# A transformer layer in one kernel: the transposed input kept in one buffer, its next block loaded late

### What does this kernel compute?

```python
q, k, v = split_heads(x @ wq + bq), split_heads(x @ wk + bk), split_heads(x @ wv + bv)
scores = jnp.einsum('bhqd,bhkd->bhqk', q, k) * scaling + attn_bias[:, None, :, :]
attn = jax.nn.softmax(scores, axis=-1)
ctx = jnp.einsum('bhij,bhjd->bhid', attn, v).transpose(0, 2, 1, 3).reshape(b, n, d)
y = _rmsnorm(x + ctx @ wo + bo, alpha1, gamma1)
ff = jax.nn.silu(y @ w1 + b1) @ w2 + b2
y = _rmsnorm(y + ff, alpha2, gamma2)
out = _layernorm(x + y)
```

### Which lines change?

The second set of xt buffers goes. The three pieces of the next block's x transposed are loaded once the projections of all pairs of the block are done (step 8 now), split by GpSimd in steps 10, 11 and 12, and used from step 13 on. The number of parts in each step follows. The stores of the previous block's third and fourth tile now stand behind these loads in the queue.

```diff
-    XT_AT = (1, 3, 7)
+    XT_AT = (10, 11, 12)
-    PARTS = (3, 3, 0, 3, 1, 2, 1, 2, 1, 2, 1, 1, 1, 1, 1, 1)
+    PARTS = (3, 3, 0, 3, 1, 2, 2, 2, 2, 0, 0, 0, 0, 2, 2, 2)
...
-        for n in range(2):
-            xt_h.append(put(f"xt_h{n}", [P, KT, TB], F32R))
-            xt_raw.append(put(f"xt_raw{n}", [P, KT, TB], at=cursor[0]))
-            xt_l.append(put(f"xt_l{n}", [P, KT, TB], F32R))
+        xt_h = put("xt_h", [P, KT, TB], F32R)
+        xt_raw = put("xt_raw", [P, KT, TB], at=cursor[0])
+        xt_l = put("xt_l", [P, KT, TB], F32R)
...
+            def next_xt(i):
+                sp.wait_ge(proj_done, i * PROJ + PROJ)
+                for k in range(KT):
+                    load_xt(i + 1, k)
-                if more:
-                    sp.wait_ge(proj_done, i * PROJ if tail else QK0)
-                    for k in range(KT):
-                        if tail:
-                            sp.wait_ge(xt_done, (i - 1) * KT + k + 1)
-                        load_xt(i + 1, 1 - odd, k)
...
                     for t in range(NT):
+                        if t == 2 and more:
+                            next_xt(i)
                         sp.wait_ge(out_done, j * NT + t + 1)
                         sp.dma_start(outf[bass.ds(j * TB + t * P, P), :], x1[:, t, :]).then_inc(out_dma[t], 16)
                 else:
                     for c in range(EARLY, NCHUNK):
+                        if c == NCHUNK - 4:
+                            next_xt(i)
                         load_chunk(c)
...
-                    sp.wait_ge(proj_done, i * PROJ)
+                    sp.wait_ge(proj_done, i * PROJ + PROJ)
                     for t in range(2):
                         load_x(xg_last[:, t, :], i, t + 2, xg_last_in[t])
```

More of the change, by code:

```diff
@@ L111, in resnorm_kernel @@
         nadj = put("nadj", [P, NT, N])
-        xt_h, xt_l, xt_raw = [], [], []
-        over_xt0 = cursor[0]
-        for n in range(2):
-            xt_h.append(put(f"xt_h{n}", [P, KT, TB], F32R))
-            xt_raw.append(put(f"xt_raw{n}", [P, KT, TB], at=cursor[0]))
-            xt_l.append(put(f"xt_l{n}", [P, KT, TB], F32R))
-        xg_last = put("xg_last", [P, 2, D], at=over_xt0)
+        over_xt = cursor[0]
+        xt_h = put("xt_h", [P, KT, TB], F32R)
+        xt_raw = put("xt_raw", [P, KT, TB], at=cursor[0])
+        xt_l = put("xt_l", [P, KT, TB], F32R)
+        xg_last = put("xg_last", [P, 2, D], at=over_xt)
         over_x1 = cursor[0]
@@ L348, in load_chunk, with load_xt @@
                                  ).then_inc(w_in[c], 16)
-            def load_xt(i, odd, k):
-                sp.dma_start(xt_raw[odd][:, k, :], x_t[k * P:(k + 1) * P, bass.ds(i * TB, TB)])\
+            def load_xt(i, k):
+                sp.dma_start(xt_raw[:, k, :], x_t[k * P:(k + 1) * P, bass.ds(i * TB, TB)])\
                     .then_inc(xt_in[k], 16)
@@ L358, in load_x, with loads_and_stores @@
                 sp.dma_start(dst, xf[bass.ds(i * TB + t * P, P), :]).then_inc(arrived, 16)
-            def loads_and_stores(i, odd, tail=True, more=True):
-                if more:
-                    sp.wait_ge(proj_done, i * PROJ if tail else QK0)
-                    for k in range(KT):
-                        if tail:
-                            sp.wait_ge(xt_done, (i - 1) * KT + k + 1)
-                        load_xt(i + 1, 1 - odd, k)
+            def next_xt(i):
+                sp.wait_ge(proj_done, i * PROJ + PROJ)
+                for k in range(KT):
+                    load_xt(i + 1, k)
+            def loads_and_stores(i, tail=True, more=True):
                 if tail:
@@ L405, in load_pair_bias @@
                     sp.dma_start(tile[64 * a:64 * a + DH, :], src[a], allow_slow_non_contiguous=True).then_inc(arrived, 16)
-            load_xt(0, 0, 0)
+            load_xt(0, 0)
             load_chunk(0)
-            load_xt(0, 0, 1)
+            load_xt(0, 1)
             load_chunk(1)
-            load_xt(0, 0, 2)
+            load_xt(0, 2)
             sp.wait_ge(zero_done, 1)
@@ L423, in _ @@
             load_adj(0)
-            loads_and_stores(0, 0, tail=False)
+            loads_and_stores(0, tail=False)
             with sp.Fori(1, NBLK - 2, 2) as i:
-                loads_and_stores(i, 1)
-                loads_and_stores(i + 1, 0)
-            loads_and_stores(NBLK - 1, 1, more=False)
+                loads_and_stores(i)
+                loads_and_stores(i + 1)
+            loads_and_stores(NBLK - 1, more=False)
             j = NBLK - 1
@@ L439, in _, with split_xt @@
         def _(pool):
-            def split_xt(i, odd, k):
+            def split_xt(i, k):
                 pool.wait_ge(xt_in[k], i * 16 + 16)
                 pool.sem_inc(pool_past, 1)
-                raw, high, low = xt_raw[odd][:, k, :], xt_h[odd][:, k, :], xt_l[odd][:, k, :]
+                raw, high, low = xt_raw[:, k, :], xt_h[:, k, :], xt_l[:, k, :]
                 pool.tensor_scalar(high, raw, 1.0, 0.0, ALU.mult, ALU.add).then_inc(xt_hi, 1)
@@ L451, in first_split @@
                 pool.wait_ge(xt_in[k], 16)
-                pool.tensor_scalar(xt_h[0][:, k, :], xt_raw[0][:, k, :], 1.0, 0.0, ALU.mult, ALU.add)\
+                pool.tensor_scalar(xt_h[:, k, :], xt_raw[:, k, :], 1.0, 0.0, ALU.mult, ALU.add)\
                     .then_inc(first_hi[k], 1)
                 pool.wait_ge(first_hi[k], 1)
-                pool.tensor_tensor(xt_l[0][:, k, :], xt_raw[0][:, k, :], xt_h[0][:, k, :].bitcast(F32), ALU.subtract)\
+                pool.tensor_tensor(xt_l[:, k, :], xt_raw[:, k, :], xt_h[:, k, :].bitcast(F32), ALU.subtract)\
                     .then_inc(first_lo[k], 1)
@@ L530, in tail_step, with work @@
                     add_xg(j, s - 2)
-            def work(i, odd, tail=True, more=True):
+            def work(i, tail=True, more=True):
                 for s in range(STEPS):
@@ L540, in work @@
                         if more and s == XT_AT[k]:
-                            split_xt(i + 1, 1 - odd, k)
+                            split_xt(i + 1, k)
                 for t in range(NT):
@@ L570, in _ @@
             negate_adj(0)
-            work(0, 0, tail=False)
+            work(0, tail=False)
             with pool.Fori(1, NBLK - 2, 2) as i:
-                work(i, 1)
-                work(i + 1, 0)
-            work(NBLK - 1, 1, more=False)
+                work(i)
+                work(i + 1)
+            work(NBLK - 1, more=False)
             for s in range(TAIL):
@@ L718, in _ @@
                     act.wait_ge(xt_in[1], 16)
-                    act.activation(xt_h[0][:, 1, :], xt_raw[0][:, 1, :], ACT.Copy).then_inc(first_hi[1], 1)
+                    act.activation(xt_h[:, 1, :], xt_raw[:, 1, :], ACT.Copy).then_inc(first_hi[1], 1)
             act.wait_ge(bias_done, 1)
@@ L906, in _ @@
                     dve.wait_ge(first_hi[1], 1)
-                    low(xt_l[0][:, 1, :], xt_raw[0][:, 1, :], None, xt_h[0][:, 1, :], first_lo[1])
+                    low(xt_l[:, 1, :], xt_raw[:, 1, :], None, xt_h[:, 1, :], first_lo[1])
             for which in range(2):
@@ L934, in three, with qk_part @@
                 return pe.matmul(o, al, bh, start=False, stop=stop)
-            def qk_part(i, odd, p, which, k, first=False):
+            def qk_part(i, p, which, k, first=False):
                 n = i * PROJ + (which if p == 0 else QK0 + VP + 2 * (p - 1) + which)
@@ L948, in qk_part, with v_tile @@
                 last = three(psum[0:PW, PROJ_BANK[which], :], wh[:, k, cols], wl[:, k, cols],
-                             xt_h[odd][:, k, :], xt_l[odd][:, k, :], start=(k == 0), stop=(k == KT - 1))
+                             xt_h[:, k, :], xt_l[:, k, :], start=(k == 0), stop=(k == KT - 1))
                 if k == KT - 1:
                     last.then_inc(proj_done, 1)
-            def v_tile(i, odd, t, ks=range(KT)):
+            def v_tile(i, t, ks=range(KT)):
                 n = i * PROJ + QK0 + t
@@ L958, in v_tile @@
                 for k in ks:
-                    last = three(psum[:, PROJ_BANK[t % 2], 0:D], xt_h[odd][:, k, tok], xt_l[odd][:, k, tok],
+                    last = three(psum[:, PROJ_BANK[t % 2], 0:D], xt_h[:, k, tok], xt_l[:, k, tok],
                                  wv_h[:, k, :], wv_l[:, k, :], start=(k == 0), stop=(k == KT - 1))
@@ L1072, in ff2, with work @@
                     last.then_inc(f2_step, 1)
-            def work(i, odd, more=True):
+            def work(i, more=True):
                 for s in range(STEPS + C_LAG):
@@ L1081, in work @@
                         if p < NPAIR:
-                            qk_part(i, odd, p, which, k)
+                            qk_part(i, p, which, k)
                         elif more:
-                            qk_part(i + 1, 1 - odd, 0, which, k)
+                            qk_part(i + 1, 0, which, k)
                     if more and s in (STEPS, STEPS + 1):
-                        v_tile(i + 1, 1 - odd, 0, range(1) if s == STEPS else range(1, KT))
```

(19 more changed lines are left out.)

### What did one profiled run look like?

The page is one execution under the profiler, slowest core; times in us unless marked ns, Lnnn a source line. Parts: engine busy times, 40 slices in busy tenths (PEclk is TensorE's granted clock), DMA queues, the critical chain, the costliest instruction groups (busy, mean ns, idle before and its releaser), DMA issues.

```text
span 1931.5 us, 34773 instructions
## 1 busy us (share of the span) xinstructions
PE 1892.1 (98%) x10816; PEld 1643.1 (85%) x10816; DVE 1113.6 (58%) x2758; ACT 1110.5 (57%) x2623; POOL 773.8 (40%) x1286
## 2 busy tenths in 40 slices
PE   8999999999999999999999999999999999999997
PEld 6788988889888898888989888898898988889876
DVE  5737557374663746647475473755737456374653
ACT  5647556474664746546565565755647456474654
POOL 4716335063450625416254251533506335062341
PEclk9999999999999999999999999999999999999999
DMA  5401102020010200102001020010201002010010
GB/s 142 126 1 38 40 9 69 2 64 14 13 65 2 77 1 17 61 2 77 1 17 61 10 69 1 26 52 10 69 1 49 29 10 69 1 61 1 17 42 17
DMA packets 51409, 69.41 MB, mean 36 GB/s; under 512 B 7696, under 2 KB 44304, under 8 KB 51216
## 3 DMA queue, kind: packets, MB, share of 16 engines
q1 hardware_dynamic: 51216, 67.01, 10.8%
HBM read 54.41 MB, written 12.58 MB: 35 GB/s over the span
## 4 chain that ended last, share of the span: by engine, by line
PE 92%; ACT 3%; issue 2%; DVE 2%; POOL 1%; DMA 1%; SPq 0%; ACTq 0%; POOLq 0%; DVEq 0%
PE psum L932 30%; PE psum L934 27%; PE psum L933 27%; PE psum L993 6%; ACT prob L614 1%; PE psum L1040 1%; DVE ctx_l L742 1%; ACT kh L596 1%; DVE pt_l L740 1%; DMA xt_raw<-in_x_t_dram 0%; DVE prob L776 0%; ACT w_h L586 0%; ACT pt_h L621 0%; DMA stage_x<-in_L_gnn_w_dram 0%; ACT ctx_h L629 0%
## 5 line engine op out<-in xcount | busy, mean ns | idle before, releaser
L476 POOL TENSOR_SCALAR prob<-prob,rrec 128x256 f32<-128x256 f32 x512 | 278.8, 556 | 276.7 <-DVE rrec L783 276.7
L491 POOL TENSOR_SCALAR ms<-ss 128x1 f32<-128x1 f32 x128 | 31.6, 247 | 792.0 <-ACT psum L661 706.5
L813 DVE SCALAR_TENSOR_TENSOR sil<-tnh,sil 128x512 f32<-128x512 f32 x192 | 137.9, 718 | 316.7 <-ACT sil L650 316.7
L614 ACT ACTIVATE prob<-prob,nmax 128x256 f32<-128x256 f32 x512 | 255.0, 501 | 67.6 <-DVE nmax L776 66.8
L776 DVE CUSTOM_DVE_ANT_0 prob<-psum,nadj 128x256 f32<-128x256 f32 x512 | 196.4, 421 | 151.3 <-PE psum L934 147.8
L934 PE MATMUL psum<-w_h,g_l 128*128 128x384 f32 x768 | 258.5, 337 | 0.0
L933 PE MATMUL psum<-w_l,g_h 128*128 128x384 f32 x768 | 257.6, 335 | 0.0
L932 PE MATMUL psum<-w_h,g_h 128*128 128x384 f32 x768 | 257.5, 335 | 0.0
L649 ACT ACTIVATE tnh<-psum,hb 128x512 f32<-128x512 f32 x192 | 131.9, 687 | 217.1 <-PE psum L934 217.1
L932 PE MATMUL psum<-x1t_h,w_h 128*128 128x512 f32 x576 | 228.7, 397 | 1.2 <-issue 1.2
L933 PE MATMUL psum<-x1t_l,w_h 128*128 128x512 f32 x576 | 229.0, 398 | 0.0
(11 more groups left out here) (118 smaller groups left out, 4641.7 us busy)
## 6 DMA issues: line engine op xcount, KB each, us to landing
xt_raw<-in_x_t_dram SPq DMA_DIRECT2D x48, 256.0 KB, 4.1
x<-in_x_dram SPq DMA_DIRECT2D x64, 192.0 KB, 2.6
out_dram<-x SPq DMA_DIRECT2D x64, 192.0 KB, 1.9
xg<-in_x_dram SPq DMA_DIRECT2D x62, 192.0 KB, 3.4
nadj<-in_adj_dram SPq DMA_DIRECT2D x16, 512.0 KB, 3.9
stage_x<-in_L_gnn_w_dram SPq DMA_DIRECT2D x12, 384.0 KB, 3.3
stage<-in_L_gnn_wq_dram SPq DMA_DIRECT2D x1, 576.0 KB, 4.0
stage<-in_L_gnn_wk_dram SPq DMA_DIRECT2D x1, 576.0 KB, 6.4
```

What stands on the lines that cost most here:

```text
L476: last = pool.tensor_scalar(prob[:, s % SLOTS, q * N:(q + 1) * N], prob[:, s % SLOTS, q * N:(q + 1) * N], rrec[:, c:c + 1], 0.0, ALU.mult, ...
L614: act.activation(part, part, ACT.Exp, bias=nmax[:, c:c + 1], scale=-1.0, accum_out=rsum[:, c:c + 1]).then_inc(exp_done, 1)
L813: dve.scalar_tensor_tensor(out=sil[:, f % 2, :], in0=tnh[:, f % 2, :], scalar=1.0, in1=sil[:, f % 2, :], op0=ALU.add, op1=ALU.mult).then_i ...
```

### How fast was the old version?

| | before |
|---|---|
| time, median of 3 runs | 1943.31 us (1943.23 to 1946.19) |
| span of the profiled execution | 1931.5 us |
| TensorE busy | 1892.1 us (98%) |
| VectorE busy | 1113.6 us (58%) |
| ScalarE busy | 1110.5 us (57%) |
| GpSimd busy | 773.8 us (40%) |
| chain that ended last | TensorE 92%, ScalarE 3%, issue 2%, VectorE 2%, GpSimd 1%, DMA 1% |

### What was predicted before the run?

TensorE was taken to bound the kernel; 0.8 us without parts and waits of 1.9 and 0.5 us made 3.2 us a block, taken as 2.8: 15 x 2.8 = 42 us, 1943.3 + 42 = 1985 us, range 1960 to 2006.

### Faster or slower?

Slower: a run takes 3.6% more time than it did.

The change makes the kernel slower: 2010.96 us median (four runs, 2002.86 to 2019.61) against 1943.67 us before (1943.23 to 1946.19), a ratio of 1.0357, 95% interval 1.0313 to 1.0400. The changed kernel also scatters more, 17 us in four runs where the one before has 3 us (and 9 us in 14 later runs).

The account below looks back on a forecast made before the run.

Parts of the forecast that it names:

- TensorE bounds the kernel and its work stays: Whole kernel: TensorE is busy 98% of the span; its work is unchanged, only moved between the 16 head steps of a block.
- The four steps without projection parts: Steps 9 to 12: without fillers the softmax chain costs TensorE 0.5 us, plus 0.3 us for step 9; about 0.8 us a block.
- TensorE waits 1.9 us for the second split: Step 13: TensorE wants the second split at 8.9 us from step 10's start, GpSimd ends it near 10.8 us.
- the end of the normalisation before the first split: Head 10's normalisation on GpSimd: ran from 5.27 to 6.2 us after step 10's start, taken as ended at 5.7 us.
- Another 0.5 us for the third split: After step 13: TensorE wants the third split at 13.4 us, GpSimd ends it near 13.9 us; another 0.5 us wait.
- Half a microsecond of 3.2 us a block won back: After the stall in each block: half a microsecond may be regained, so 2.8 us is taken instead of 3.2 us.
- The sum of the idle times is the loss: All blocks: the loss is TensorE's lost time, 3.2 us a block, 48 us over 15 blocks, before any gain back.
- The strongest counter-case: Steps 10 to 13: splits fall in GpSimd's idle time, step 13 waits for nothing; 1944 or 1940 us; same 0.04, faster 0.03.

### Why was the prediction wrong?

The measured outcome, 67 us more, has one cause with two parts. GpSimd now splits the next block's x into high and low parts in three steps that follow each other, right ahead of its use. That puts three splits of about 2 us and three normalisations of about 1 us into one queue, while TensorE passes these steps in 2.2 to 2.3 us each. TensorE then waits about 2.2 us for the second piece in every block: its idle time rose from 39.4 to 73.0 us. And after 10 of the 14 stalls in the blocks 1 to 14 its granted clock fell to 1.2 GHz for 3 to 7 us, which lost 29.1 us; in the whole kernel the loss to the clock rose from 8.2 to 43.0 us. With the projection parts and the splits moved as in the change, but two buffers and early loads kept, the kernel took 2013.4 us against 1940.0; the whole change with the stall filled with matmuls that nobody reads took 1978.2 us.

Point by point, the prediction said:

- TensorE bounds the kernel and its work stays. Right: 10816 matmuls before and after, 98% and 96% busy.
- The four steps without projection parts cost 0.8 us a block, 12 us in all. Wrong, they cost nothing that can be measured: with the parts alone moved the kernel took 1941.0 us against 1940.0 (ratio 0.9994 to 1.0019).
- TensorE waits 1.9 us for the second split. Right in mechanism and nearly in size: 2.15 us. The prediction moved the end of the normalisation before the first split from 6.2 to 5.7 us after the start of step 10; it ended at 6.25 us (1172.93 + 0.94 - 1167.62), where the trace of before had it. What the normalisation needs was there at 4.5 us, but GpSimd had small operations of the previous block ahead of it until 5.3 us. Left as read, the sum would have given 2.4 us.
- Another 0.5 us for the third split. Not there: this split ended at 1181.91 and TensorE came to it at 1181.97. The prediction had counted 3.1 us for GpSimd from the end of the second split to that of the third and 2.6 us for TensorE's way; they took 2.87 and 2.93 us.
- Half a microsecond of 3.2 us a block won back, so 2.8 us, 42 us in 15 blocks. No run shows such a gain. The kernel in which the wait stays but is filled with matmuls lost 38 us, so the sum for the wait was nearly right, in part by luck: the terms of 0.8 and 0.5 us that are not there stand against a wait that was put too small and a gain that nothing shows.
- The sum of the idle times is the loss. This is the step that failed. The prediction let TensorE work on at full speed after each stall. The lower clock, which its sum put at nothing, cost 29.1 us after the stalls of the blocks 1 to 14 of the profiled execution, and 29 us by the run with the stall filled (38.1 us behind the kernel before instead of 67.3); it put the time above the range's end of 2006 us. The other 6.8 us of lower clock, in block 0, also appear when the projection parts alone are moved, in a kernel that is no slower than before.

The strongest counter-case, that the normalisations run far enough ahead and the splits fall in idle time, did not happen: GpSimd was busy 98% of the windows around the stall (3.92 of 4 us), though 39% over the span. It was not far off: with the first split in step 7 and the second in step 10, and the third left in step 12, the kernel took 1953.6 us.

The trace of before already showed what a stall can do to the clock. Its windows in the last block, where TensorE waits for VectorE, with the granted clock as the third figure from the end:

```profile
1860.00:1862.00 2.00, 1.51 (x11) 1.08 (x9) 1.39 (x4) 1.21 (x4) 0.99 (x3) 1.00 0.00 0
1862.00:1864.00 2.00, 0.80 (x5) 0.56 (x6) 0.98 (x2) 0.02 (x1) 0.74 (x2) 0.99 0.00 0
1864.00:1866.00 2.00, 0.80 (x4) 0.43 (x3) 1.17 (x2) 1.84 (x3) 1.43 (x2) 0.50 0.00 0
1866.00:1868.00 2.00, 2.00 (x6) 1.52 (x6) 0.90 (x2) 0.00 (x0) 2.00 (x3) 0.50 0.00 0
1868.00:1870.00 2.00, 2.00 (x6) 1.61 (x5) 0.00 (x0) 0.10 (x1) 2.00 (x3) 0.50 0.00 0
1870.00:1872.00 2.00, 2.00 (x8) 1.59 (x7) 0.72 (x1) 1.21 (x3) 2.00 (x3) 0.80 0.00 0
```

Around 1864 us the clock fell, after idle stretches of 0.90 and 0.79 us with little between them and with a third, of 1.20 us, to come; then TensorE worked without a pause at half clock until 1871 us. These 3.4 us, times the stalls that the prediction foresaw in every block, were the term to weigh. As an estimate from these rows, a fall after each of 15 stalls would have added 51 us; 29 us came. The same trace has six single idle stretches of 1.07 to 1.55 us without a fall, so it could not say whether a single one of 2 us would be followed by one. The Trainium skill, page "TensorE: Matmul & The Clock Gate", Part 1 ("HAM oscillation"), prices such a stretch as the throttled time times one half (1 less 1.2/2.4). The traces agree over the whole kernel: by that rule the loss rose by 34.8 us, and TensorE was busy 36.0 us longer with the same instructions. For the single stretch of 6.9 us the rule gives 3.4 us, and the same work took 3.0 us longer. The same section describes a kernel in which each wait for a transfer, of about 3 to 5 us, throttles TensorE again. Here the wait is for another engine and shorter, 2.12 to 2.24 us, and still was followed by a fall in 10 of 14 blocks of the changed kernel; for this kernel the measurement decides.

A word on GpSimd's price: the same subtraction of a 128 x 512 piece took 1.28 us on GpSimd and 0.69 us on VectorE (which does one piece of block 0). The Trainium skill, "GPSIMD Engine Reference", section 3.1, gives a ratio of 1.96 for a sum of two tensors; here it is about 1.85, for a difference.

### What carries over to other kernels?

Ask of a moved helper task not how busy its engine is on average (GpSimd: 40%) but how much of its queue lies between the task's earliest start and its first use, beside what is already in that queue. Where TensorE bounds the kernel, a new regular stall is to be priced twice, for the idle time and for the stretch at 1.2 GHz that may follow it; here, in the blocks 1 to 14, the first was 31 us and the second 29 us. Before predicting, look in the trace of before for what the granted clock did after its own gaps.

### What did the runs show of the hardware?

- A stall of 2.12 to 2.24 us, after TensorE had been busy all along, was followed by a fall to the lower clock in 10 of 14 blocks of the changed kernel, and in 12 of 14 in the kernel with the splits late but two buffers and early loads.
- The falls are not spread evenly. In both kernels the stalls of the even blocks last 2.21 to 2.24 us, and all 14 of them were followed by a fall that cost 3.4 us. The stalls of the odd blocks last 2.12 to 2.15 us; 8 of 14 were followed by a fall, of 1.7 or 5.1 us. Whether the longer stall decides this, or what else differs between odd and even blocks, was not tested and stays open.
- Shorter idle stretches: after the 14 stalls of 0.68 to 0.69 us there was no fall. Of 36 single idle stretches of 1.04 to 1.61 us, six in each of the six traces, two were followed by a fall of 1.7 us.
- In these blocks each fall cost about 1.7, 3.4 or 5.1 us of TensorE time, in the sums of the windows, and nothing between these.
- This irregularity is a likely source of the changed kernel's scatter: the executions of 2002.86 and 2019.61 us had mean granted clocks of 0.979 and 0.969, and 0.010 of 2000 us is 20 us. No run tested it apart.
